# K's mixed input handed on in two halves, and the first half of K's product in the order of the input's rows

## What was changed

VectorE signals once more, after the second of the four row groups of K's mix. GpSimd waits for that signal, adds the first two row groups and signals; then it waits for the whole mix as before and adds the other two. `k.0` waits for the first half alone, goes through the row groups in the outer loop with both column groups in the inner one, and waits for the whole input before the third row group. `k.1` and the other inputs are as before. The number of matmuls is the same.

```diff
+        mixk_half, x5k_half = sem("mixk_half"), sem("x5k_half")
...
                 elif name in MIXES:
-                    _, _, q, turn_ = MIXES[name]
-                    gp.wait_ge(mix_ready, a.count(5, turn_ + 1))
-                    t = x5[q][:, :, :].rearrange("p g (b t) -> p (g b) t", b=NB)
-                    gp.tensor_tensor(t, t, xnT[:, :, :, 1:L1].rearrange("p g b t -> p (g b) t"),
-                                     ALU.add).then_inc(x5_ready, 1)
+                    t = x5[MIXES[name][2]][:, :, :].rearrange("p g (b t) -> p (g b) t", b=NB)
+                    old = xnT[:, :, :, 1:L1].rearrange("p g b t -> p (g b) t")
+                    if name == "mixK":
+                        gp.wait_ge(mixk_half, a.count(1, 1))
+                        gp.tensor_tensor(t[:, 0:TB // 64, :], t[:, 0:TB // 64, :], old[:, 0:TB // 64, :], ALU.add)\
+                          .then_inc(x5k_half, 1)
+                        t, old = t[:, TB // 64:, :], old[:, TB // 64:, :]
+                    gp.wait_ge(mix_ready, a.count(5, MIXES[name][3] + 1))
+                    gp.tensor_tensor(t, t, old, ALU.add).then_inc(x5_ready, 1)
...
+                        if name == "mixK" and g == 1:
+                            last.then_inc(mixk_half, 1)
                     last.then_inc(mix_ready, 1)
...
+            def columns_k(ps, source, whole):
+
+                for k in range(G):
+                    if k == G // 2:
+                        pe.wait_ge(x5_ready, whole)
+                    for g in range(2):
+                        last = pe.matmul(ps[:, 0, TB * g:TB * (g + 1)], wts[:, WK, k, g * P:(g + 1) * P],
+                                         source[:, k, :], start=(k == 0 and g == 0), stop=(k == G - 1),
+                                         skip_group_check=True)
+                return last
...
-                    pe.wait_ge(x5_ready, a.count(5, turn_ + 1))
-                    last = columns(ps, m, x5[q], part)
+                    whole = a.count(5, turn_ + 1)
+                    if name == "k" and part == 0:
+                        pe.wait_ge(x5k_half, a.count(1, 1))
+                        last = columns_k(ps, x5[q], whole)
+                    else:
+                        pe.wait_ge(x5_ready, whole)
+                        last = columns(ps, m, x5[q], part)
```

## The program it belongs to

```python
xn = _ln(x, ln1_w, ln1_b)
sx = _token_shift(xn, state[:, i1])
xxx = jnp.tanh((xn + sx * maa_x) @ maa_w1).reshape(b, l, 5, 1, EXTRA_MAA)
xxx = jnp.matmul(xxx, maa_w2).reshape(b, l, 5, E)
x5 = xn[:, :, None] + sx[:, :, None] * (maa_stack + xxx)
w = jnp.exp(-jnp.exp(time_decay + jnp.tanh(x5[:, :, 1] @ decay_w1) @ decay_w2))
k = (x5[:, :, 0] @ Wk.T).reshape(b, l, H, S)      # r, v, g: the same with x5[3], x5[2], x5[4]
# then a recurrence over the tokens in 32 heads, group norm, gate, Wo, and the channel mix
```

## Where the time went without the edit

| | |
|---|---|
| median of 3 runs | 1581.18 us (1573.75 to 1581.38) |
| profiled execution | 1582.75 us, span 1580.9 us |
| TensorE matmul busy | 1515.7 us (96%) |
| VectorE busy | 912.5 us (58%) |
| GpSimd busy | 593.3 us (38%) |
| ScalarE busy | 515.9 us (33%) |
| granted TensorE clock, mean | 0.989 of full speed |

### One profiled run, no edit

One profiled execution on the slowest core, in us unless ns is written; L12 is line 12 of the kernel. 1 busy time (PEld: TensorE's weight loads), 2 busy tenths in 40 slices (PEclk: granted clock), 3 DMA queues, 4 the chain that ended last, 5 costly groups with the idle time before them and its releaser, 6 DMA issues.

```text
span 1580.9 us, 50481 instructions
## 1 busy us (share of the span) xinstructions
PE 1515.7 (96%) x22184; PEld 1098.7 (70%) x22184; DVE 912.5 (58%) x1990; ACT 515.9 (33%) x910; POOL 593.3 (38%) x512
## 2 busy tenths in 40 slices
PE   7889899999999999999999999999999999999888
PEld 7777676768667677776767677675866767776454
DVE  2565657466574655667465575645657465565542
ACT  1224323334233233423333333332423323332331
POOL 2342524335251532625244262423525144252311
PEclk9999999999999999999999999999999999999999
DMA  7011102011020111102011020201102011020200
GB/s 289 4 45 42 41 12 66 26 36 52 7 72 16 52 39 34 54 5 74 16 39 52 27 61 5 72 19 36 52 14 65 16 46 45 14 60 6 75 8 27
DMA packets 56444, 68.03 MB, mean 43 GB/s; under 512 B 23265, under 2 KB 40033, under 8 KB 55201
## 3 DMA queue, kind: packets, MB, share of 16 engines
q1 hardware_dynamic: 56224, 64.79, 13.5%
HBM read 43.75 MB, written 8.39 MB: 33 GB/s over the span
## 4 chain that ended last, share of the span: by engine, by line
PE 82%; DVE 12%; POOL 2%; issue 2%; ACT 1%; DVEq 0%; ACTq 0%; POOLq 0%
PE pair L1151 30%; PE pair L1159 21%; PE at_ps L1080 4%; PE at_ps L1073 3%; DVE x L706 3%; PE pair L1167 3%; PE att_ps L1142 2%; PE pair L1204 2%; POOL x L476 2%; PE pair L1240 2%; PE pair L1183 2%; PE pair L1242 2%; PE att_ps L1129 1%; DVE cu L619 1%; PE pair L1247 1%
## 5 line engine op out<-in xcount | busy, mean ns | idle before, releaser
L1151 PE MATMUL pair<-x,wts 128*128 128x256 f32 x2048 | 466.4, 382 | 7.9 <-POOL x L476 7.6
L1151 PEld LDWEIGHTS pair<-x,wts 128*128 128x128 f32 x2048 | 380.4, 190 | 65.3 <-ACT zt L922 8.0
L476 POOL TENSOR_TENSOR x<-x,xnT 128x1024 f32<-128x1024 f32 x80 | 174.0, 2176 | 302.1 <-DVE x L706 302.1
L706 DVE SCALAR_TENSOR_TENSOR x<-pair,vecs,sx 128x256 f32<-128x256 f32 x320 | 132.1, 475 | 247.1 <-PE pair L1183 139.5
L903 ACT ACTIVATE at<-at_ps 128x512 f32<-128x512 f32 x128 | 76.1, 594 | 299.5 <-PE at_ps L1080 261.7
L1159 PE MATMUL pair<-wts,cen 128*128 128x512 f32 x240 | 114.0, 619 | 2.2 <-DVE x L706 2.2
L1080 PE MATMUL at_ps<-rm,kc 128*16 128x128 f32 (+1 forms) x2048 | 110.7, 275 | 3.6 <-issue 3.6
L1159 PE MATMUL pair<-wts,yT 128*128 128x512 f32 x240 | 113.2, 615 | 0.0
L1151 PE MATMUL pair<-yT,wts 128*128 128x256 f32 x480 | 110.1, 382 | 0.3 <-DVE gT L738 0.3
L1159 PE MATMUL pair<-wts,sx 128*128 128x512 f32 x240 | 109.0, 598 | 0.7 <-ACT cen L889 0.7
L433 POOL TENSOR_TENSOR rT<-rT,t 128x256 f32<-128x256 f32 x32 | 23.7, 740 | 206.8 <-DVE p L593 206.8
(11 more groups left out here) (195 smaller groups left out, 2498.9 us busy)
## 6 DMA issues: line engine op xcount, KB each, us to landing
rm<-rst SPq DMA_DIRECT2D x1024, 12.0 KB
xu<-in_x SPq DMA_DIRECT2D x16, 512.0 KB
wts<-in_wts SPq DMA_DIRECT2D x8, 1024.0 KB, 13.8
kvs<-in_s SPq DMA_DIRECT2D x32, 256.0 KB, 3.0
s<-in_s SPq DMA_DIRECT2D x32, 256.0 KB, 3.6
x<-in_x SPq DMA_DIRECT2D x15, 512.0 KB, 4.2
out<-sx SPq DMA_DIRECT2D x15, 512.0 KB, 3.0
prev<-in_prev SPq DMA_DIRECT2D x32, 4.0 KB, 3.9
```

The lines of the kernel that those rows point to most:

```text
L476: gp.tensor_tensor(t, t, xnT[:, :, :, 1:L1].rearrange("p g b t -> p (g b) t"), ALU.add).then_inc(x5_ready, 1)
L706: last = ve.scalar_tensor_tensor(seqs(x5[q], g), ps[:, :, g * L:(g + 1) * L], vecs[:, vec, g:g + 1], seqs(sx, g), ALU.add, ALU.mult)
L1151: last = pe.matmul(ps[:, g // 2, TB * (g % 2):TB * (g % 2 + 1)], wts[:, m, k, g * P:(g + 1) * P], source[:, k, :], start=(k == 0), stop=(k ...
```

## A guess before measuring

TensorE was taken to bound the kernel, matmuls filling 96% of the span. Of 7.6 us waiting for GpSimd's add, 13 steps would each regain 0.38 us, 4.9 us in all: 1576.3 us, range 1571.5 to 1581.5.

## Measured

Run time stayed within half a per cent, down by 0.4%.

| | before | after |
|---|---|---|
| median of 20 runs each | 1581.28 us (1573.75 to 1583.94) | 1573.15 us (1569.68 to 1578.0) |
| ratio of the two | | 0.996, 95% interval 0.9948 to 0.9972 |
| span of the profiled execution | 1580.9 us | 1570.9 us |
| matmul busy in it | 1515.7 us | 1511.4 us |

The kernel is faster, by 0.4%. The medians lie 8.1 us apart; the ratio, which is not the quotient of these two medians (0.995), is worth 0.004 x 1581.28 = 6.3 us, with 4.4 to 8.2 us for its interval.

The account below looks back on a forecast made before the run.

Parts of the forecast that it names:

- GpSimd's wait lies on the path and would go: Before the first product of k, TensorE waits for GpSimd's add in 13 steps, 7.6 us in all; the change ends that.
- the tanh of z would then hold the product: k.0 needs z's bank, whose tanh ends at 840.18; k.0 would begin near 840.3, not 840.07.
- table load of 1.28 us: On ScalarE, the tanh that reads z's bank stands behind a table load of 1.28 us and ends at 840.18.
- The size: At k.0, a gain of about 0.38 us a step, in 13 steps 4.9 us.
- the start after the tanh: k.0 would start the same 0.14 us after the tanh's end at 840.18, so near 840.3.
- a term that the sum had at nothing: k.0's matmuls in the other order are as many and as long, added waits already met: allowed nothing.
- the count of the steps: The gain at k.0 was counted in 13 steps: 13 x 0.38 = 4.9 us.
- each half of the add: GpSimd's halves at up to 1.5 us: first done at 839.0, second near 840.5, needed four matmuls into k.0.
- GpSimd free about 1 us earlier: GpSimd is free about 1 us earlier for the scaling and R's add, which no large TensorE wait hangs on.
- The way to the other side: Alternating column groups or k.0's inner wait cost TensorE 0.8 us in 15 steps, 12 us: 1588 us; slower by over 0.5%: 0.07.

## Looking back

### Why the prediction was right

The prediction was 1576.3 us, 4.9 us less than before, with a range of 1571.5 to 1581.5 us; the kernel took 1573.15 us, and the ratio to before, 0.996 (0.9948 to 0.9972), is a gain of 6.3 us, or 4.4 to 8.2.

**The main cause.** The program takes its 16 blocks through one step each. In 12 of these steps TensorE stood idle, mostly for 0.61 us, in front of the first product of k, until GpSimd had added the normed input to all 1,024 columns (2.18 us, begun only when VectorE's four mix instructions were done). In two halves of 1.18 us, the first begun after two of the four, the add was complete 0.28 us before the tanh of z had ended (z is the low rank product for w, and ScalarE reads it from PSUM). That tanh is now the last thing that the product needs, and TensorE's wait fell to 0.16 us. The hand-off in two halves alone, with the product in its old order and waiting for the whole input, has all of the gain: 1574.09 us, 0.9962 (0.9947 to 0.9977) of the time before, and an undisturbed step of 92.61 us, against 92.62 with the whole change.

**That GpSimd's wait lies on the path and would go: right.** The waits of TensorE for such adds went from 7.6 us in 13 places to 0.8 us in one. An undisturbed step shrank from 93.05 to 92.62 us.

**That the tanh of z would then hold the product: right.** The product takes over the PSUM bank of z, so it has to wait until ScalarE has read z. With the tanh put off by 0.28 us, by two spare activations ahead of it, an undisturbed step grew by 0.29 us after the change and by nothing before it, where the add ended later and hid it. (In four of its sixteen steps the kernel before with this delay did wait for the tanh, for up to 0.34 us.) The prediction named a table load of 1.28 us ahead of this tanh. The Trainium skill, "ScalarE: Activation LUTs", section "What ACT_TABLE_LOAD costs", puts the load at about 1283 ns, and this trace agrees, with 1283 ns for each of the 14 ahead of this tanh. The same section adds some 1380 ns of drain to every switch to another set of tables; that does not show in the step read here, where the load began as the activation before it ended (838.60 and 838.59 us, before the change) and the tanh followed 0.02 us behind the load.

**The size: a little low.** The term that was mis-sized is the start after the tanh. I had taken over 0.14 us, the distance from the end of GpSimd's add to the first matmul; behind the tanh it was 837.27 - 837.22 = 0.05 us. (With 0.14 us the start would have been 840.32, and the gain 0.36 us; rounding to 840.3 made it 0.38.) TensorE's idle time fell by 0.45 us in an undisturbed step. The product's 16 matmuls then took 3.72 us instead of 3.69, with the old order as with the new, a term that the sum had at nothing; so the step gained 0.42 us.

In the count of the steps I was off the other way. Of the 13 waits for GpSimd's add before the change the first, 0.82 us near 29.5 us, is that of V's product and stayed, so that 12 were this product's, 6.8 us in all, and the 13 weight loads that waited for the tanh are not those of the same 13 products. The 6.8 us became 1.4, a gain of 5.4 us by the waits, which lies inside the 4.4 to 8.2 us of the ratio.

The list of waits does not hold all of the gain. The stretch from the first tanh of z to the second took 78.91, 78.79 and 78.65 us in the three traces in which the add is one instruction (the kernel before, the order of the matmuls alone, the later tanh before the change), and 77.64, 77.98 and 77.66 us in the three in which it is two (the change, the hand-off in two halves alone, the later tanh after the change): 1.0 us less on average, at a granted clock of 0.98 of full speed in all six. No wait of this product for GpSimd is listed in that stretch; its first matmul moved from 44.31 to 44.05 us, and where the rest comes from stays open. As an estimate from these rows, 5.4 us of waits, less 9 x 0.03 us for the longer matmuls, and this 1.0 us make 6.1 us, near the 6.3 us of the ratio.

The traces alone would say more. From the first tanh of z to the last the two differ by 1371.32 - 1362.65 = 8.67 us, but with the order of the matmuls alone changed, a kernel with steps as long as before, the same distance was 1366.69 us. Some steps are slowed in one trace and not in the other: two steps between about 1026 and 1219 us took 96.47 and 96.39 us before, at a granted clock of 0.98 of full speed, and 94.13 and 94.35 us after, at 1.00; the other way round, one step took 94.49 us before, at 1.00, and 96.63 after, at 0.98. Of the 20 runs after the change, the shortest (1569.68 us) had a mean granted clock of 0.995 and the longest (1578.0 us) 0.987. So the whole 8.1 us between the medians can't be put down to the change.

**What the sum did not separate.** The prediction gave each half of the add up to 1.5 us, for want of a row of that size, and so put the whole input at 840.5 us, about where it had been, and let the product live on its first half. Measured, a half is 1.18 us: from the start of the first to the end of the second it is 2.32 us, only 0.14 us longer than the one add, and it begins 0.78 us earlier in relation to the mix. So from the end of the mix to the end of the add it was 2.26 us before and 1.62 after, 0.64 us less (the prediction had GpSimd free about 1 us earlier). The complete input is early enough by itself. The row by row order was not needed for anything; and it would have given the second half more time than the 1.5 us allowed, as the product asks for it at its middle, 3.69 / 2 = 1.85 us in.

**The way to the other side: it did not come.** It was that two column groups taken alternately in one bank, with a wait in the middle, cost TensorE 0.8 us a step. With the order alone changed the kernel took 0.9998 of the time before (0.9986 to 1.0011), and the 16 matmuls 3.69 us as before; the wait in the middle had been met when it was reached, as it had after the change. The Trainium skill, "PSUM — Partial Sum Buffer", section "Terms", says of the zero region that one matmul with the first flag (`start` in the diff) clears the marks of what has been written over the whole bank that holds its output, on the quarters of the partitions that it writes; by that rule the second column group may not set the flag once the first has begun, as the diff has it. The measured 3.69 us tells only that one flag for both groups costs no time.

### What to carry to other kernels

When one engine hands a tile to the next in a single instruction behind a chain of smaller ones, splitting it so that its first part overlaps the chain can be enough, as it was here; the consumer need not be reordered to use the parts. Before estimating such a gain, list all that the waiting instruction needs (its data, its bank's last reader, its own engine) with their end times: the gain ends at the second latest and not at the whole idle time. Here the tanh had ended 0.36 us ahead of the add, and the idle time fell by 0.45 us of its 0.61, as the start also followed the tanh 0.09 us closer than it had followed the add. Where two views name different releasers, the end times in the timeline decide which of them was last.

### What the runs showed of the hardware that was not expected

A GpSimd add of two f32 tiles took 2.18 us over 1,024 columns and 1.18 us over 512: (2.18 - 1.18) / 512 = 1.95 ns a column and 0.18 us fixed, an estimate from two sizes; cut in two, the add took 0.14 us longer. Behind the tanh TensorE started 0.05 us after its recorded end, behind GpSimd's add 0.14 us.
